# Set-up moved into a layernorm, a Silu that reads the accumulators, decay steps moved, expert weights gated by two engines, output stored by quarters

## The diff under test

- Trigonometric layer: the layernorm ahead of it is now called inside it. VectorE's ten small set-up steps run at the head of that layernorm, and GpSimd's memset and 32 column copies run behind its squares in the same layernorm. At the end of the block, the last four of sixteen column groups of products go into the banks of the sums, so that both last products can run without waiting for a copy; ScalarE takes the Silu of the last eight groups straight from PSUM, where VectorE copied them to SBUF before.
- Decay retrieval: the first Exp of the decays, the addition and the reciprocal go to the head of the preparing block; Ln, the four Exp and the mask stay at its end. Eight matmuls with the identity, whose product nobody reads, are put behind TensorE's last work there.
- Gated expert: the loop is unrolled; even sequences' weights are gated by GpSimd, odd ones by ScalarE, which reads the expert's number itself; four buffers in place of two, for weights and for products. Each quarter of h is stored as soon as its eight sequences are added; the block for the store is gone.

```diff
-def layernorm(nc, core, tag, pieces, gaps=None, units=range(4), fetch=None):
+def layernorm(nc, core, tag, pieces, gaps=None, units=range(4), fetch=None, ve_first=None, pool_last=None):
...
+                if pool_last is not None:
+                    pool_last(pool)
...
+                if ve_first is not None:
+                    ve_first(ve)
                 centre(0)
...
-def trig_ffn(nc, core, dram):
+def trig_ffn(nc, core, dram, pieces):
...
+        def set_up_scales(ve):
+            ve.scalar_tensor_tensor(absw[:], W["f1_w"][:], -1.0, W["f1_w"][:], ALU.mult, ALU.max).then_inc(set_up, 1)
...
+            ve.tensor_tensor(shift[:], shift[:], shift_f[:], ALU.add).then_inc(set_up, 1)
+            ve.wait_ge(set_up, 10)
+
+        def set_up_columns(pool):
+            pool.memset(cols[:], 0.0).then_inc(cols_made, 1)
+            pool.wait_ge(cols_made, 1)
+            for r in range(R):
+                for cs, name in ((0, "f1_attn_cos"), (1, "f1_attn_sin")):
+                    pool.tensor_copy(cols[:, :, r, cs, R * cs + r], W[name][:, QUAD * r:QUAD * (r + 1)])
+
+        layernorm(nc, core, "f1_ln", pieces, ve_first=set_up_scales, pool_last=set_up_columns)
...
+        last_ps = [sum_ps[s][q] for s in range(2) for q in range(BANKS)]
+        banks = lambda c, q: last_ps if (c, q) == (CHUNKS - 1, BANKS - 1) else y_ps
...
-                    if c or q:
+                    if c == CHUNKS - 1:
+                        pe.wait_ge(y_sb, GROUPS * BANKS * c)
+                    elif c or q:
                         pe.wait_ge(y_sb, GROUPS * (BANKS * c + q))
...
-                            mm = pe.matmul(y_ps[p][:, 0:N], proj[rows, j], sums[j][q][rows, :], start=(j == 0), stop=(j == QUAD - 1))
+                            mm = pe.matmul(banks(c, q)[p][:, 0:N], proj[rows, j], sums[j][q][rows, :], start=(j == 0), stop=(j == QUAD - 1))
...
-                pe.wait_ge(cols_made, 2)
...
-                for n in range(CHUNKS * BANKS):
+                for n in range((CHUNKS - 1) * BANKS):
                     act.wait_ge(y_sb, GROUPS * (n + 1))
                     y = core.normed[:, n * GROUPS * N:(n + 1) * GROUPS * N]
                     act.activation(y, y, ACT.Silu, scale=-1.0).then_inc(e_made, 1)
+                for q in range(BANKS):
+                    act.wait_ge(y_made, BANKS * (CHUNKS - 1) + q + 1)
+                    for p in range(GROUPS):
+                        t0 = (CHUNKS - 1) * T + (GROUPS * q + p) * N
+                        a = act.activation(core.normed[:, t0:t0 + N], banks(CHUNKS - 1, q)[p][:, 0:N], ACT.Silu, scale=-1.0)
+                    a.then_inc(e_made, 1)
...
-                for q in range(BANKS):
-                    leave_product(CHUNKS - 1, q)
...
 def unit_heads(...):
+                for n in range(8):
+                    pe.matmul(raw_ps[0][0][:, 0:P], W["ident"][:], W["ident"][:], start=True, stop=True)
...
             def _(act):
+                act.activation(log_decay[:], W["a2_decay"][:], ACT.Exp, scale=-1.0).then_inc(decay_made, 1)
                 for u in range(UNITS + 1):
...
-                act.activation(log_decay[:], W["a2_decay"][:], ACT.Exp, scale=-1.0).then_inc(decay_made, 1)
                 act.wait_ge(decay_made, 3)
                 act.activation(log_decay[:], log_decay[:], ACT.Ln).then_inc(decay_made, 1)
...
+                ve.wait_ge(decay_made, 1)
+                ve.tensor_scalar(log_decay[:], log_decay[:], 1.0, None, ALU.add).then_inc(decay_made, 1)
+                ve.wait_ge(decay_made, 2)
+                ve.reciprocal(log_decay[:], log_decay[:]).then_inc(decay_made, 1)
                 for u in range(UNITS + 2):
...
-def gated_expert(nc, core):
+def gated_expert(nc, core, out):
...
+    RING, QUARTER = 4, BATCH // 4
...
+            @block.sync
+            def _(sp):
+                for q in range(4):
+                    sp.wait_ge(h_made, QUARTER * (q + 1))
+                    part = slice(q * QUARTER * SEQ, (q + 1) * QUARTER * SEQ)
+                    sp.dma_start(out[:, part], core.h[:, part]).then_inc(stored, 16)
+                sp.wait_ge(stored, 64)
...
+                for b in range(BATCH):
+                    pe.wait_ge((w_pool, w_act)[b % 2], b // 2 + 1)
+                    if b >= RING:
+                        pe.wait_ge(h_made, b - RING + 1)
+                    pe.matmul(y_ps[b % RING][:, 0:SEQ], w_sel[b % RING][:], core.normed[:, b * SEQ:(b + 1) * SEQ],
+                              start=True, stop=True).then_inc(y_made, 1)
...
+                act.wait_ge(v, 13)
+                for b in range(1, BATCH, 2):
+                    e = act.value_load(which_row[0:1, b:b + 1], min_val=0, max_val=EXPERTS - 1)
+                    if b >= RING:
+                        act.wait_ge(y_made, b - RING + 1)
+                    act.activation(w_sel[b % RING][:], W["f3_we"][:, ds(e * P, P)], ACT.Copy, scale=gates[:, b:b + 1]).then_inc(w_act, 1)
...
-                with pool.Fori(0, BATCH // SLOTS) as i:
-                    for s in S2:
-                        b = pool.snap(SLOTS * i + s)
-                        e = pool.value_load(which_row[0:1, ds(b, 1)], min_val=0, max_val=EXPERTS - 1)
-                        pool.wait_ge(y_made, freed(b))
-                        pool.tensor_tensor(w_sel[s][:], W["f3_we"][:, ds(e * P, P)],
-                                           gates[:, ds(b, 1)].broadcast_to([P, P]), ALU.mult).then_inc(w_made, 1)
+                for b in range(0, BATCH, 2):
+                    e = pool.value_load(which_row[0:1, b:b + 1], min_val=0, max_val=EXPERTS - 1)
+                    if b >= RING:
+                        pool.wait_ge(y_made, b - RING + 1)
+                    pool.tensor_tensor(w_sel[b % RING][:], W["f3_we"][:, ds(e * P, P)],
+                                       gates[:, b:b + 1].broadcast_to([P, P]), ALU.mult).then_inc(w_pool, 1)
...
-def store_output(nc, core, out):
...
-        layernorm(nc, core, "f1_ln", flat_out)
-        trig_ffn(nc, core, dram)
+        trig_ffn(nc, core, dram, flat_out)
...
-        gated_expert(nc, core)
-        store_output(nc, core, out)
+        gated_expert(nc, core, out)
```

More of the change, by code:

```diff
@@ L1362, in trig_ffn @@
         shift_f = sb("shift_f", [P, NF])
+        proj_in, set_up, angle_made, sin_at_made, cos_raw_made, cos_at_made, value_made, used = (
+            sem(n) for n in ("proj_in", "set_up", "angle_made", "sin_at_made", "cos_raw_made", "cos_at_made", "value_made", "used"))
+        sums_sb, y_made, y_sb, e_made = (sem(n) for n in ("sums_sb", "y_made", "y_sb", "e_made"))
+        cols_made = sem("cols_made")
+        add_part = lambda eng, n: eng.tensor_tensor(core.h[:, n * GROUPS * N:(n + 1) * GROUPS * N], core.h[:, n * GROUPS * N:(n + 1) * GROUPS * N],
+                                                    core.normed[:, n * GROUPS * N:(n + 1) * GROUPS * N], ALU.add)
+        def set_up_scales(ve):
+            ve.scalar_tensor_tensor(absw[:], W["f1_w"][:], -1.0, W["f1_w"][:], ALU.mult, ALU.max).then_inc(set_up, 1)
+            ve.wait_ge(set_up, 1)
+            ve.tensor_scalar(absw[:], absw[:], 1.0, STEP, ALU.add, ALU.mult).then_inc(set_up, 1)
+            ve.wait_ge(set_up, 2)
+            ve.reciprocal(scale[:], absw[:]).then_inc(set_up, 1)
+            ve.tensor_scalar(shift[:], W["f1_b"][:], 1.0 / STEP, None, ALU.mult).then_inc(set_up, 1)
+            ve.wait_ge(set_up, 4)
+            ve.tensor_copy(shift_i[:], shift[:]).then_inc(set_up, 1)
+            ve.wait_ge(set_up, 5)
+            ve.tensor_copy(shift_f[:], shift_i[:]).then_inc(set_up, 1)
+            ve.tensor_scalar(shift_i[:], shift_i[:], LUT - 1, None, ALU.bitwise_and).then_inc(set_up, 1)
+            ve.wait_ge(set_up, 7)
+            ve.tensor_tensor(shift[:], shift[:], shift_f[:], ALU.subtract).then_inc(set_up, 1)
+            ve.wait_ge(set_up, 8)
+            ve.tensor_copy(shift_f[:], shift_i[:]).then_inc(set_up, 1)
+            ve.wait_ge(set_up, 9)
+            ve.tensor_tensor(shift[:], shift[:], shift_f[:], ALU.add).then_inc(set_up, 1)
[7 more added lines that the diff above has]
+        layernorm(nc, core, "f1_ln", pieces, ve_first=set_up_scales, pool_last=set_up_columns)
         angle = sb("angle", [P, 2, T], I16)
@@ L1504, in _ @@
             def _(pool):
[L1505 to L1510, removed]
                 for n in range(BANKS):
@@ L1658, in _ @@
                         inverse(u - 1)
[L1659 to L1662, removed]
                 ve.wait_ge(decay_made, 5)
@@ L2028, in _ @@
                         ve.tensor_tensor(h_of(b), h_of(b), u_ps[G - 1][:, OUT], ALU.add).then_inc(h_made, 1)
-def gated_expert(nc, core):
+def gated_expert(nc, core, out):
     EXPERTS = 16
     W = core.w
-    S2 = range(SLOTS)
+    RING, QUARTER = 4, BATCH // 4
     with ExitStack() as ctx:
@@ L2056, in gated_expert @@
         biases = sb("biases", [P, BATCH])
-        w_sel = [sb(f"w_sel{s}", [P, P]) for s in S2]
+        w_sel = [sb(f"w_sel{s}", [P, P]) for s in range(RING)]
```

(26 more changed lines are left out.)

## The program it belongs to

```python
def _L1_ffn_ref(x, W, B_param, attn_cos, attn_sin, proj_cos_w, proj_sin_w):   # 64 frequencies
    wavelength = 1.0 + jnp.abs(W)
    theta = x[..., None, :] / wavelength + B_param
    sin_theta, cos_theta = _lookup_sin_cos(theta)          # a table of 1024 steps
    cos_sum = jnp.sum(cos_theta * attn_cos, axis=-1)
    sin_sum = jnp.sum(sin_theta * attn_sin, axis=-1)
    out = jnp.einsum('bsn,dn->bsd', cos_sum, proj_cos_w) + jnp.einsum('bsn,dn->bsd', sin_sum, proj_sin_w)
    return jax.nn.silu(out)

def _L2_attn_ref(x, ...):
    q = _l2norm(x @ shared_q_w); k = _l2norm(x @ shared_k_w); v = x @ v_w
    ...
    decay = jax.nn.sigmoid(decay_logits)
    decay_w = decay[:, None, None] ** expo[None] * mask[None]
    scores = scores * decay_w[None]
    ...

def _L3_ffn_ref(x, Wg, bg, We, be):                        # 16 experts
    scores = jax.nn.softmax(jnp.mean(x, axis=1) @ Wg + bg, axis=-1)
    idx = jnp.argmax(scores, axis=-1)
    gate = jnp.take_along_axis(scores, idx[:, None], axis=-1)
    y = jnp.einsum('bsd,bdo->bso', x, We[idx]) + be[idx][:, None, :]
    return gate[:, :, None] * y

    h = h + _L1_attn_ref(_layernorm(h), ...)
    h = h + _L1_ffn_ref(_layernorm(h), ...)
    h = h + _L2_attn_ref(_layernorm(h), ...)
    ...
    h = h + _L3_ffn_ref(_layernorm(h), ...)
```

## The kernel as it stood

| | us |
|---|---|
| median of 3 runs (2160.96 to 2169.54) | 2161.8 |
| the profiled execution's own time | 2167.13 |
| its span in the profile | 2165.4 |
| busy: PE 74%, DVE 75%, ACT 62%, POOL 29% | 1605.7, 1614.1, 1348.3, 628.7 |

### Its profile

One profiled execution on the slowest core, in us unless ns is written; L12 is line 12 of the kernel. 1 busy time (PEld: TensorE's weight loads), 2 busy tenths in 40 slices (PEclk: granted clock), 3 DMA queues, 4 the chain that ended last, 5 costly groups with the idle time before them and its releaser, 6 DMA issues. The chain is left out here.

```text
span 2165.4 us, 42518 instructions
## 1 busy us (share of the span) xinstructions
PE 1605.7 (74%) x14892; PEld 1120.4 (52%) x14892; DVE 1614.1 (75%) x4109; ACT 1348.3 (62%) x3315; POOL 628.7 (29%) x931
## 2 busy tenths in 40 slices
PE   3799996996645555655557697876666799999985
PEld 1488873444512222322234474765555578888853
DVE  5656668998699888988856555899999456655554
ACT  1258773552159999999982202499999366666640
POOL 2135544443130000000013101266666233333322
PEclk8799998997679999999998798899999699999995
DMA  5000011000000000000000000000000000000001
GB/s 154 7 9 14 15 57 57 30 20 1 1 6 2 1 1 1 1 1 1 1 1 1 1 2 1 7 10 10 9 10 8 1 1 2 2 1 1 2 1 43
DMA packets 29007, 26.63 MB, mean 12 GB/s; under 512 B 11170, under 2 KB 23120, under 8 KB 28672
## 3 DMA queue, kind: packets, MB, share of 16 engines
q1 hardware_dynamic: 27360, 22.26, 3.5%
q0 software_dynamic: 864, 1.43, 0.3%
q10 hardware_dynamic: 576, 0.26, 0.0%
HBM read 16.96 MB, written 2.34 MB: 9 GB/s over the span
## 5 line engine op out<-in xcount | busy, mean ns | idle before, releaser
L1411 PE MATMUL f_sum_ps<-f_value,f_cols 128*32 128x282 f32 x4096 | 271.6, 406 | 231.6 <-ACT f_value L1427 214.2
L1411 PEld LDWEIGHTS f_sum_ps<-f_value,f_cols 128*32 128x32 f32 x4096 | 121.8, 110 | 381.4 <-ACT f_value L1427 266.0
L1427 ACT ACTIVATE f_value<-f_sin_at 128x4512 f32<-128x4512 int16 x64 | 252.7, 3949 | 8.5 <-DVE f_sin_at L1466 8.5
L1427 ACT ACTIVATE f_value<-f_cos_at 128x4512 f32<-128x4512 int16 x64 | 252.7, 3948 | 0.0
L1458 DVE TENSOR_SCALAR f_angle<-normed,f_scale,f_shift 128x2256 int16<-128x2256 f32 x128 | 180.1, 1449 | 0.0
L795 PE MATMUL f_s_ps<-f_k_all,f_qbd 128*128 128x141 f32 x576 | 98.1, 309 | 91.3 <-ACT f_prob L872 87.7
L1965 ACT ACTIVATE a_prob<-a_s_ps,a_negmax 128x141 f32<-128x141 f32 x288 | 105.3, 375 | 76.0 <-DVE a_negmax L2000 75.2
L1843 POOL TENSOR_TENSOR a_prob<-a_prob,a_rinv 128x384 f32<-128x384 f32 x96 | 79.5, 828 | 247.8 <-DVE a_rinv L2012 247.8
L1374 POOL TENSOR_TENSOR h<-h,normed 128x1128 f32<-128x1128 f32 x2 | 5.1, 2570 | 490.4 <-ACT normed L1431 490.4
L795 PEld LDWEIGHTS f_s_ps<-f_k_all,f_qbd 128*128 128x128 f32 x576 | 78.7, 198 | 113.9 <-ACT f_prob L872 69.8
L1466 DVE TENSOR_SCALAR f_sin_at<-f_angle 128x4512 int16<-128x4512 int16 x64 | 85.4, 1335 | 43.0 <-ACT f_value L1427 42.6
(11 more groups left out here) (363 smaller groups left out, 4476.4 us busy)
## 6 DMA issues: line engine op xcount, KB each, us to landing
m_w<-in_m_w SPq DMA_DIRECT2D x16, 256.0 KB, 2.9
m_share<-expert_share SPq DMA_DIRECT2D x8, 512.0 KB, 9.0
f_qbd<-f_q_all SPq DMA_DIRECT2D x256, 8.8 KB, 1.8
a_qbd<-a_q_all SPq DMA_DIRECT2D x128, 17.6 KB, 1.9
out_h<-h SPq DMA_DIRECT2D x4, 564.0 KB, 4.3
tok_x<-in_x SPq DMA_DIRECT2D x4, 512.0 KB, 12.9
h<-in_txt POOLq DMA_DIRECT2D x1, 1232.0 KB, 12.2
w_f_we<-in_f_we SPq DMA_DIRECT2D x1, 1024.0 KB
```

Of the source, the lines that this page charges most:

```text
L1411: mm = pe.matmul(sum_ps[j % 2][q][32 * p:32 * (p + 1), 0:N], cols[:, j, r, cs], value[a % 3][:, i, t0:t0 + N], start=(r == 0 and cs == 1), ...
L1427: act.activation(value[a % 3][:], at[k % 2][:], ACT.Sin, bias=-math.pi, scale=STEP).then_inc(value_made, 1)
```

## Measured

New time over old: 0.9844, so faster.

The changed kernel took 2132.57 us (median of 4 runs, 2128.97 to 2133.3); the kernel before, beside it, 2165.67 us (4 runs, 2160.96 to 2170.05). The ratio is 0.9844 with a 95% interval of 0.9815 to 0.9874: faster by 33 us by the medians and by 34 us by the ratio. The range given was 2125 to 2147 us. Of all 24 times of the kernel before in this study, half lie between 2161.0 and 2162.7 us and half between 2167.9 and 2172.5 us at the same code, so the difference depends on how many of each were drawn: against the lower half the changed kernel is 29 us faster, against the upper half 37 us.

A forecast was written before the change was run, and what follows sets the result against it. No single engine was taken to bound the changed places; each is a short serial stretch at a block's edge. The terms 5 + 2.8 + 3 + 12 + 4, about 27 us, take 2161.8 to 2135 us, range 2125 to 2147.

The forecast's parts named there:

- five places of the gain: Trigonometric layer's start 5 us and end 2.8, decay 3, expert loop 12, store 4: about 27 us together.
- The loop: Gated expert's 32 products: 31.6 us paced by GpSimd becomes about 19 us bounded by TensorE, so 12 us go.
- the forecast's 0.55: Expert loop: TensorE's time per product at 1.2 GHz, 0.55 to 0.6 us, taken as the bound with two engines gating.
- the optimistic end: Expert loop: a clock that rises inside the loop, allowed for at one end of the range 2125 to 2147 us.
- The way to no gain: Expert loop: ScalarE's register read takes about 2.5 us, loop 48 us, kernel 2164 us; chances 0.05 within 0.5%, 0.01 slower.
- The store: Kernel's end: of the 7.7 us store only the last quarter remains behind the loop, so 4 us go.
- Start of the trigonometric layer: Set-up before the first angle moves into the layernorm, delaying its first copy by perhaps 0.5 us; 5 us go.
- End of the trigonometric layer: Block's end: two 1.53 us copies leave the chain, the Silu from PSUM gives a little back; 2.8 us go.
- Decay: End of preparation: 1.6 us go though identity matmuls hold TensorE to about 1228.0, plus about 1.4 through the clock: 3 us.

## Looking back

### Why the prediction was right

The prediction was 2135 us, 27 us less than the 2161.8 us measured then; the kernel took 2132.57 us, 33 us less than the 2165.67 us measured beside it (ratio 0.9844, interval 0.9815 to 0.9874). The main cause of the gain is the last loop: with the gated expert and the store changed alone, the loop took 14.9 us in place of 32.0 and the tail behind it 3.2 us in place of 7.8, which is 21.7 us; the changed stretches together give 34.5 us between the two profiled executions. The forecast had all five places of the gain, but its sum of 27 us was 8 us short of these 34.5, and 5 of the 8 us lie in the loop. That 2135 lies only 2.4 us from the measured median is in part luck: the sum was taken from a median of 2161.8 us, and with one more run that median is 2165.67 us.

**The loop (forecast 12 us, measured 17.1): the mechanism was right, the price was wrong.** It was said that GpSimd's register read and multiply pace the 32 products, and that with ScalarE beside it TensorE would pace them at 0.55 to 0.6 us each at 1.2 GHz. TensorE does pace the first half at that clock, but at 0.47 us per sequence (one of GpSimd's multiplies every 0.94 us, each released by a product). No row stands behind the forecast's 0.55; its nearest price was 0.52 us for a product with the identity, from a short burst of four, and at 0.47 us the same reasoning gives 15 us. The granted clock rose to 1.00 in the second half, which was thought of as the optimistic end; it gave little, 0.43 us per sequence in place of 0.47, since the register reads of the two engines took over as the limit and TensorE was busy only 2.69 of 3.70 us.

**What the forecast left out: neither half of the remedy works alone.** The change unrolls the loop, adds ScalarE as a second engine for the weights and doubles the buffers. Unrolled, with GpSimd alone and two buffers, the loop took 26.3 us; a second engine took it to 24.4, four buffers to 25.0, and both to 14.9. Two limits lay close together: one engine's pace (0.78 us per sequence with buffers to spare) and the round trip through two buffers (1.48 us for two sequences, 0.74 each). Taking away one leaves the other; only behind both comes TensorE (0.47). Unrolling by itself was worth 5.7 us, which the forecast had not priced apart.

**The way to no gain** that the prediction named was a slow register read on ScalarE, 2.5 us, and a loop of 48 us. ScalarE's multiplies start as little as 0.65 us apart (0.40 us of work and a gap of 0.25 us), so its read is no dearer than GpSimd's, whose smallest gap is 0.28 us.

**The store (4 us, measured 4.6).** Only the last quarter is behind the last addition; the tail was 3.1 to 3.2 us in all six traces in which the store went by quarters, whatever the loop.

**Start of the trigonometric layer (5 us, measured 5.5).** The ten small set-up steps on VectorE now run at the head of the layernorm, ahead of its first copy. That copy starts 2.48 us behind the layernorm's table load, directly behind the last step, where it started after 2.30 and 2.05 us in the two traces with the old order; the forecast had put 0.5 us on this. The whole layernorm took 25.5 to 26.2 us with the steps and 25.7 and 26.2 us without. A part of the 5.6 us that the first angle used to wait for the set-up was not work: one step on 64 elements took 3.25 us beside GpSimd's memset (614.11 to 617.36, the memset from 613.80 to 617.31), and 0.20 us in the layernorm, where GpSimd was idle. The Trainium skill, "SBUF — State Buffer", section "Who interferes with whom", says that VectorE and GpSimd share a port pair under an exclusive lock, that a tensor_scalar can take it, and that "the other fully blocks"; by that rule, this trace agrees. In the layernorm the memset ran beside a reciprocal on VectorE, which took its usual 1.91 us.

**End of the trigonometric layer (2.8 us, measured 3.2).** Two copies of 1.53 us left the chain and the second product no longer waited for one; the four Silu that read the accumulators take 1.30 us together, where one of 1.14 us stood behind each copy. The stretch was 11.0 us in all six traces with this end and 14.3 us in both without.

**Decay (3 us, measured 4.8 in the profiled pair, but not in every trace).** At the end of the preparation the early decay steps were moved to its head and eight matmuls with the identity, whose product nobody reads, were added. The matmuls were forecast to hold the block for 2 us behind the mask and to give 1.4 us back through the clock. They took 3.78 us and held it 1.6 us; with them left out, the stretch from the last Sqrt to the retrieval's first copy took 20.1 us, with them 17.5, before 22.3. By these three traces the moved steps gave 2.2 us and the matmuls 2.6 us. But with the old steps the stretch took 23.7 and 23.9 us in two further traces, and in one of four traces that had the matmuls the clock fell back and it took 20.3 us, so that they gave nothing.

**What the forecast had at zero.** The layernorm and the preparation ahead of that stretch lost 1.6 us in the profiled pair. About 1 us of it is there with the trigonometric layer alone changed: the two together took 86.1 and 86.5 us in the traces with the old layer and 87.4 us with the new layer and the old preparation. The granted clock in the first 10 us of the preparation was 0.73 and 0.77 with the old layer and 0.64 to 0.67 in the six traces with the new one; why the clock rises later there is not shown. ScalarE now loads Exp's tables at the head of the preparation and Sqrt's before the first root. The Trainium skill, "ScalarE: Activation LUTs", section "Table sets: the hidden batching unit", gives exp and then sqrt as two loads from different sets, at about 2.7 us each; the trace shows both loads, at 1.28 us each. What they cost is small at most: the five traces that have them took 86.8 to 88.1 us for the two stretches, and the one with the new layer but not these loads 87.4 us.

**What stays open.** The trigonometric layer changed alone shortened its own stretch by 8.8 us, but the kernel by only 0.2 to 7 us. In its trace 1.0 us went again in the next layernorm and preparation, at a lower granted clock, and 1.6 us in the retrieval, which is within what that code varies; the rest is not accounted for. The last loop and the store alone gave 21.7 us in their stretches and 11 to 24 us in the kernel's time. Only one execution of the kernel before was profiled, at 2167.13 us, so how its stretches vary is known from that one and from the unchanged code of two other kernels. The sparse attention took 365.3 to 370.6 us at the same code and the part ahead of the trigonometric layer 587.7 to 591.9 us, and 3.7 us of the 38.2 us between the two profiled executions are of that kind. Why one register read in a few takes about 0.6 us longer, on both engines, was not found.

### What to carry to other kernels

List every limit of a short pipelined loop before pricing a remedy: the pace of each engine, the round trip through its buffers, and the engine behind them. A second producer and deeper buffers were worth 1.9 and 1.3 us alone and 11.4 us together, so test them together before dropping either. Work on constants can be hidden in an earlier block where the engine waits for its first data, but look at what runs beside it there, such as a neighbour's memset. Read a gain of a few us from the length of its own stretch, and then look at the stretches behind it, since the granted clock there can take part of it back.

### What the runs showed of the hardware

- The granted clock does not follow the code alone: with the same code ahead, it stayed up after the identity matmuls in three traces and fell back to 0.50 in a fourth, 2.9 us dearer in the stretch up to the retrieval's first copy. The Trainium skill, "TensorE: Matmul & The Clock Gate", Part 1, says that the default state is throttled and that "activity releases the throttle"; the three traces agree, and in the fourth the clock was 0.82 over 5 us in which TensorE was busy for 4.20 and then 0.50 over the next 5 us, in which it was busy throughout.
- At 1.2 GHz a product of 128x128 weights and 141 float32 columns costs 0.47 us when one follows the other without a gap. With GpSimd alone, with two buffers, and with both, the loop took 24.4 to 26.3 us and the granted clock was 0.50 from its start to its end; in the loop of 14.9 us, where TensorE worked without a gap from its first product on, it rose to 1.00 before the middle.
- A register read and the multiply that uses it repeat every 0.68 us on GpSimd and every 0.65 us on ScalarE, with a longer gap every few turns. In a register loop with two buffers the pair took 0.96 us on GpSimd, unrolled with the same two buffers 0.82 us.
- The granted clock in a stretch can change with code ahead of it: in the first 10 us of the decay preparation it was 0.73 and 0.77 in the two traces with the old trigonometric layer and 0.64 to 0.67 in the six with the new one.
